# Delta rule in chunks: order of the second half's inverse loads, a staging place for tile 15, transposing copies moved to ScalarE, nine elimination rows ahead

## The edit

Four things change. (1) Tile 15 gets staging places of its own for its matrices and its diagonal blocks (`work[:, 9728:10880]`), and its waits for tile 11's stores go. (2) The two turns go from DVE to ACT: that of half 0 behind the tenth key block (n = 9), that of half 1 at i = -1 between `row_scales` and `keep_solution(0)`; SP waits for ACT's count. (3) DVE inverts nine rows of half 1 ahead of the loop (15 to 7) in place of ten, and the other six at i = -5 (rows 6, 5), -4 (4, 3), -3 (2) and -2 (1). (4) SP's order behind the stores of half 1: couplings of group 2 first, then, once the transposed inverses have landed, those of group 2 (f=1) are loaded, then attention of group 1, and only then comes the wait for the plain inverses' store.

```diff
             if n < GP:
                 return stay[:, n]
+            if n == NT - 1:
+                return work[:, 9728:10496].rearrange("p (w h t) -> p w h t", w=2, h=H)
...
+        def blocks_of(n):
+
+            if n == NT - 1:
+                return work[:, 10496:10880].rearrange("p (k c) -> p k c", k=NB)
+            return diag[:, n % ST]
...
-            sp.wait_ge(s_inv, at(INVERTED[0] + 1))
+            sp.wait_ge(s_ka, at(TURNED[0]))
             store_inverses(1, 0, nt_flat)
...
-            sp.wait_ge(s_inv, at(INVERTED[1] + 1))
+            sp.wait_ge(s_ka, at(TURNED[1]))
             store_inverses(1, 1, nt_flat)
             store_inverses(0, 1, nb_flat)
-            for f in range(2):
-                sp.wait_ge(s_inv_out[1][f], 32)
+            load_couplings(2)
+            sp.wait_ge(s_inv_out[1][1], 32)
+            load_inverses(1, 2)
             load_attention(1)
-            load_inverses(1, 2)
-            load_couplings(2)
+            sp.wait_ge(s_inv_out[1][0], 32)
             load_inverses(0, 2)
             load_inverses(1, 3)
             load_couplings(3)
...
                 act.wait_ge(s_mat, at(n + 1))
-                if n >= ST:
+                if ST <= n < NT - 1:
                     act.wait_ge(s_mat_out[n % ST], stored(n // ST))
...
+            def turn_inverses(k):
+
+                act.wait_ge(s_inv, at(INVERTED[k]))
+                act.activation(nt_flat[k].rearrange("p t (h i) -> p h t i", h=HH), nb[k].rearrange("p h i t -> p h t i"),
+                               ACT.Copy).then_inc(s_ka, 1)
...
                 keep_key_block(n)
+                if n == 9:
+                    turn_inverses(0)
...
+                if i == -1:
+                    turn_inverses(1)
                 if 0 <= i + 1 < NT:
                     keep_solution(i + 1)
...
-                if n >= GP + ST:
+                if GP + ST <= n < NT - 1:
                     dve.wait_ge(s_mat_out[v], stored(n // ST))
                     dve.wait_ge(s_dg, at(n - ST + 1))
...
-            def turn_inverses(k):
-
-                dve.wait_ge(s_inv, at(INVERTED[k]))
-                dve.tensor_tensor(nt_flat[k].rearrange("p t (h i) -> p h t i", h=HH), nb[k].rearrange("p h i t -> p h t i"),
-                                  over(over(consts[:, C_ONE:C_ONE + BL], 1, BL), 1, HH), ALU.mult).then_inc(s_inv, 1)
-
             dve.wait_ge(s_blk_in[0], XT_READ + 2 * 16 * NB)
             eliminate(0, range(BL - 1, 0, -1))
-            turn_inverses(0)
             dve.wait_ge(s_blk_in[1], XT_READ + 2 * 16 * NB)
-            eliminate(1, range(BL - 1, 5, -1))
+            eliminate(1, range(BL - 1, 6, -1))
+            later = {-5: (6, 5), -4: (4, 3), -3: (2,), -2: (1,)}
...
-                if i < 0:
-                    eliminate(1, [-i])
-                if i == 0:
-                    turn_inverses(1)
+                eliminate(1, later.get(i, ()))
```

More of the change, by code:

```diff
@@ L304, in build @@
         tmp = arena[:, 7680:7872].rearrange("p (h n) -> p h n", h=HH)
-        INVERTED = [2 + 2 * (BL - 1), 3 + 4 * (BL - 1)]
+        INVERTED = [2 + 2 * (BL - 1), 2 + 4 * (BL - 1)]
+        TURNED = [2, 3]
         s_inv = counted("dve", "inversion_step")
@@ L398, in build @@
         s_kd = counted("dve", "context_dve_step")
-        s_ka = counted("act", "context_act_step")
+        s_ka = counted("act", "context_act_step_then_inverses_turned")
         s_kp = counted("pool", "rotary_pool_step")
@@ L541, in store_matrices @@
                     sp.wait_ge(s_mat, at(n + 1))
-                    sp.dma_start(mats_dr[n], mats[:, u].rearrange("p w h t -> p (w h t)")).then_inc(s_mat_out[u], 16)
+                    sp.dma_start(mats_dr[n], mats_of(n).rearrange("p w h t -> p (w h t)")).then_inc(s_mat_out[u], 16)
                 sp.wait_ge(s_dg, at(n + 1))
-                sp.dma_start(blocks_dr[n], diag[:, u].rearrange("p k c -> p (k c)")).then_inc(s_mat_out[u], 16)
+                sp.dma_start(blocks_dr[n], blocks_of(n).rearrange("p k c -> p (k c)")).then_inc(s_mat_out[u], 16)
                 if GP <= n < 2 * GP:
@@ L1257, in stage_diagonal @@
                 act.wait_ge(s_mat, at(n + 1))
-                if n >= ST:
+                if ST <= n < NT - 1:
                     act.wait_ge(s_mat_out[n % ST], stored(n // ST))
-                act.activation(diag[:, n % ST].rearrange("p k (h t) -> p h k t", h=H),
+                act.activation(blocks_of(n).rearrange("p k (h t) -> p h k t", h=H),
                                mats_of(n)[:, 1].rearrange("p h (k t) -> p h k t", k=NB), ACT.Copy).then_inc(s_dg, 1)
```

## The computation

```
S = S * exp(g_t)
delta = (v_t - k_t . S) * b_t
S = S + k_t * delta
o_t = q_t . S
```

## Where the time went without the edit

| what | value |
|---|---|
| median of 3 runs | 578.25 us (576.12 to 583.83) |
| the profiled execution, own time | 574.96 us |
| its span | 573.1 us, mean granted TensorE clock 0.938 |
| busy in the span | PE 476.7 us, DVE 356.3, ACT 265.2, POOL 242.1 |
| the pipeline over tiles (first to last of its PE work) | 169.3 to 280.3 us of the span |

### Its profile

One profiled execution on the slowest core, in us unless ns is written; L12 is line 12 of the kernel. 1 busy time (PEld: TensorE's weight loads), 2 busy tenths in 40 slices (PEclk: granted clock), 3 DMA queues, 4 the chain that ended last, 5 costly groups with the idle time before them and its releaser, 6 DMA issues.

```text
span 573.1 us, 15162 instructions
## 1 busy us (share of the span) xinstructions
PE 476.7 (83%) x5652; PEld 346.7 (60%) x5652; DVE 356.3 (62%) x759; ACT 265.2 (46%) x661; POOL 242.1 (42%) x305
## 2 busy tenths in 40 slices
PE   5969889478589879999579999969847789999755
PEld 2434344245469879998457777644533578888644
DVE  0759468479788636667748787749401246666536
ACT  2557565535562424445456777654200034444416
POOL 0328021246116475743744546201677015555600
PEclk9989999789799979999989999989977889999969
DMA  8995000016760560103390000000232625554284
GB/s 298 305 351 29 0 0 0 2 42 238 251 123 16 122 199 18 59 3 68 93 392 24 4 2 2 3 2 0 87 109 107 248 84 165 169 170 134 84 295 163
DMA packets 65631, 63.91 MB, mean 112 GB/s; under 512 B 33289, under 2 KB 55835, under 8 KB 65435
## 3 DMA queue, kind: packets, MB, share of 16 engines
q1 hardware_dynamic: 61723, 52.22, 29.7%
q0 software_dynamic: 3840, 10.75, 5.4%
HBM read 34.73 MB, written 28.23 MB: 110 GB/s over the span
## 4 chain that ended last, share of the span: by engine, by line
PE 42%; another core or an unknown queue 28%; DVE 13%; DMA 5%; issue 4%; SPq 3%; ACT 3%; POOL 0%; POOLq 0%; ACTq 0%; DVEq 0%
PE ps L1095 8%; DVE work L1513 5%; PE ps L680 5%; PE ps L902 4%; PE ps L1110 3%; PE ps L670 3%; PE ps L883 2%; PE ps L845 2%; PE ps L868 2%; PE ps L834 2%; PE ps L856 2%; DMA work<-slots_dr 2%; PE ps L1086 2%; PE ps L822 2%
## 5 line engine op out<-in xcount | busy, mean ns | idle before, releaser
L1513 DVE SCALAR_TENSOR_TENSOR work<-ps,colp,work 96x504 f32<-96x504 f32 (+5 forms) x84 | 59.6, 729 | 22.8 <-ACT work L1166 20.8
L2076 POOL DMA_INDIRECT rows_dr<-work x48 | 45.8, 955 | 55.7 <-issue 29.7
L1095 PE MATMUL ps<-vsg,work 128*128 x192 | 51.0, 389 | 0.4 <-ACT work L1447 0.4
L680 PE MATMUL ps<-xT,front 128*96 128x512 f32 (+3 forms) x112 | 50.5, 595 | 0.0
L1999 POOL TENSOR_TENSOR arena<-front,consts 128x384 f32<-128x384 f32 x32 | 27.7, 868 | 37.2 <-DMA front<-inverse_dr 32.0
L1037 PE MATMUL ps<-xT,front 128*128 128x512 f32 x64 | 32.0, 658 | 13.0 <-DVE arena L1777 12.9
L670 PE MATMUL ps<-front,work 128*128 128x396 f32 x64 | 26.8, 568 | 15.0 <-ACT ab L1159 8.1
L2069 POOL DMA_INDIRECT slots_dr<-work,slots_i x32 | 30.9, 965 | 18.3 <-issue 9.4
L1845 DVE TENSOR_TENSOR work<-ps,xT 128x256 f32<-128x256 f32 x48 | 20.4, 425 | 28.6 <-PE ps L1095 28.6
L1095 PEld LDWEIGHTS ps<-vsg,work 128*128 128x128 f32 x192 | 33.4, 194 | 3.4 <-issue 0.7
L1453 ACT ACTIVATE work<-work 128x128 f32<-128x128 f32 x48 | 14.8, 309 | 43.6 <-DVE work L1845 34.9
(11 more groups left out here) (234 smaller groups left out, 1276.1 us busy)
## 6 DMA issues: line engine op xcount, KB each, us to landing
slots_dr<-zero SPq DMA_DIRECT2D x24, 272.0 KB, 4.0
work<-slots_dr SPq DMA_DIRECT2D x48, 136.0 KB
vsg<-wexp_dram SPq DMA_DIRECT2D x4, 1536.0 KB, 15.0
vsg<-rows_dr SPq DMA_DIRECT2D x8, 512.0 KB
blocks_dr<-work SPq DMA_DIRECT2D x16, 192.0 KB, 2.7
mats_dr<-work SPq DMA_DIRECT2D x8, 384.0 KB, 3.1
work<-mats_dr SPq DMA_DIRECT2D x3, 768.0 KB, 5.9
xT<-xt_dram SPq DMA_DIRECT2D x4, 512.0 KB, 8.2
```

Of the source, the lines that this page charges most:

```text
L680: mm = pe.matmul(ps[0:ROWS[j], BANK[j], :], wc3[:, k, CH0[j]:CH0[j] + ROWS[j]], xT3[:, k, bass.ds(g * GT, GT)], start=(k == 0), stop=(k == ...
L1095: mm = pe.matmul(ps[:, 2 + j % 2, 0:2 * F], xgT[:, j % 2, k, :], wres[:, bass.ds(e + k * 2 * F, 2 * F)], start=(k == 0), stop=(k == KD - 1))
L1513: dve.scalar_tensor_tensor(y[:, :, d:T], z[:, :, 0:T - d], taps[0:r, j, KSZ - 1 - d:KSZ - d], y[:, :, d:T], ALU.mult, ALU.add).then_inc(s_ ...
L2076: pool.indirect_dma_start(out=rows_dr, out_offset=bass.IndirectOffsetOnAxis(ap=xg[:, j % XG, S_DEST:S_DEST + 1].bitcast(U32), axis=0), in_ ...
```

## A guess before measuring

PE's chain through the tile pipeline was taken as the bound, with a hole ahead of `solve(4)`. Hole -7.7 and start with rows -0.5 gave -8.2 us, 578.25 to 570.0 us; range 566 to 575.5.

## Measured

The edit saved 0.97% of the run time.

| what | before | after |
|---|---|---|
| median | 580.86 us (576.12 to 585.24, 22 runs) | 575.61 us (570.04 to 587.20, 22 runs) |
| ratio to before | | 0.9903, 95% interval 0.9874 to 0.9931 |
| the profiled execution | 574.96 us | 576.88 us |
| its first `couple_first` to its last projection | 172.29 to 278.71 us | 171.42 to 272.57 us |

What follows compares the result with a forecast made beforehand.

Steps and rivals of the forecast that it cites:

- Faster by less than 2%: Whole kernel: forecast 570.0 us against 578.25; a time within 2% of before was given 0.84.
- the range: Whole kernel's measured time: from 566 to 575.5 us.
- The hole, -7.7: PE from `attend(3)` to `attend(4)`: POOL's load comes in time, 13.88 us becomes 6.16; -7.7 us, bounds 0 and -7.7.
- its cover: POOL ahead of PE's `solve(4)`: POOL may be late by 3.3 us for nothing.
- The turn on ACT, price 0: ACT's turn of half 1: 0.90 us, `keep_solution(0)` covered by about a quarter us; price 0, bounds -0.2 and +1.
- The start, -0.5: Start and rows together: half 0's store 0.7 us earlier, `couple_first(0)` 0.8 or more; -0.5 us, bounds +0.5 and -1.3.
- the rows (4, 3): DVE at i = -4, ahead of `add_second(0)`: two rows where one stood, taking back 0.3 to 0.5 us.
- the ninth row: Nine rows in place of ten ahead of the loop: `mask_coupled(0)`, awaited by `couple_first(0)`, 0.8 us or more earlier.
- new wait in the old place: Rival at `solve(4)`: POOL's load lands behind couplings, leaving 2 us of hole; gain 6.2, 572 us; chance 0.09.
- the lower clock that I had excluded: PE behind a 2 us hole ahead of `solve(4)`: no lower clock follows.
- More: Rival at the start: tile 15's stores move, SP's loads start 2.1 us earlier; gain 10.3, 568 us; chance 0.08.
- Slower: Rival at both ACT turns: each over 5.5 us makes the kernel slower; at 7 us, 581; chance 0.05.

Runs made afterwards that it cites:

- run 2: Changed kernel with SP's old order put back (both stores awaited, attention, POOL's load, couplings); 571.05 us, ratio 0.9898.
- run 1: Kernel before with SP's new order alone, turns on DVE and ten rows kept; 573.84 us against 577.06, ratio 0.9958.
- run 6: As run 5, with ACT's turn of half 1 moved behind `keep_solution(0)`; 571.10 us, ratio 0.9873.
- run 8: As run 5, with half 1's turn on DVE too, at the end of i = -2; 572.23 us, ratio 0.9900.
- run 4: Kernel before with tile 15's own staging places alone; 578.96 us against 577.06, ratio 1.0038.
- run 3: Changed kernel with ACT's turn of half 1 moved behind `keep_solution(0)`; 571.90 us, ratio 0.9914.
- run 5: Changed kernel without tile 15's own places and with half 0's turn on DVE again; 572.27 us against 579.18, ratio 0.9892.
- run 9: As run 6, attention group 1 and loads behind it held until `couple_second(5)` is done, rows (6, 5), (4), (3, 2), (1); 572.65 us, ratio 0.9861.
- run 7: As run 6, with couplings of group 2, attention group 1 and loads behind them held until `couple_second(5)` is done; 571.76 us, ratio 0.9898.
- Run 12: As run 6, with six more small matmuls on PE ahead of the pipeline (38 in place of 32); 572.55 us in one run.
- run 11: As run 6, with half 1's rows in the loop as (6, 5), (4), (3, 2), (1); 573.04 us, ratio 0.9885.

## Review

### Why the prediction was right, and what it missed

Faster by less than 2% came true. The 570.0 us did not: 575.61 lies 0.1 us above the range. 2.6 of the 5.6 us between them are the reference: three runs gave the kernel before 578.25, 22 gave 580.86. The rest is the gain, 8.2 forecast and 5.25 between the medians (6.14 in the two traces). In the traces 2.1 us are missing from the forecast: 1.3 by stops that no step had, 0.54 by the turn on ACT, the rest small. By the steps:

- *The hole, -7.7: right.* 13.88 us became 6.16. The working that led there held too: stores at 182.15 (7.0 us earlier; I had 7.4), couplings at 185.72 (184.3), the load for POOL at 186.79 (186 to 187.6). By the load behind another 768 KB I had 191 to 192.5; POOL went on at 193.08, 0.46 us late and later than I had, but within its cover (run 2). Here the trace agrees with the rule of the Trainium skill ("DMA: Bandwidth & Descriptors", section "Queues, rings and completion order"): in run 1 the load was issued at 193.06 behind the couplings, and POOL had it at 198.28, 5.2 us later, where the median of such loads is 2.9. It is part of why the order alone was worth only half.
- *The turn on ACT, price 0: the term that was mis-sized.* I took 0.98 ns an element from two copies, one with packed rows and one in packed runs of 16 elements, 0.90 us in all, and called `keep_solution(0)` covered by a quarter of a us. It took 1.54 and 1.57 us, and `attend(0)` came 0.54 late (the row shows 0.37 idle; PE's groups, 0.87 long and 0.70 apart, overlap by the other 0.17). The prediction had named this: 1.53 us would cost 0.4. Runs 6 and 8 confirm it: the wait goes when the turn stands behind the keep, or on DVE. The other rule of the Trainium skill that I had weighed ("SBUF — State Buffer", section "Door 1: The DMA port swizzle (why [64,N] ≈ [32,N])"), that accesses which cross to a new line pay, had led to 1.4 us and was a better guide than my slope. DVE's own turn, 1.53 us in the trace of before, was the nearest row, and I should have taken it.
- *The start, -0.5: right by two errors.* SP's store of half 0 did not come 0.7 us earlier: the loads of the blocks start later with tile 15's places than without (4.0 to 5.0 us behind the issue of the last store in the four kernels with them, 3.4 to 3.7 in the ten without). After, ACT's turn is over at 161.55, but SP is in these loads until 161.88 (156.77 + 5.11) and stores then; before, SP was free at 161.12 and waited for the turn. Why the loads start later isn't settled. POOL's start, which I had 0.3 to 0.7 us earlier, came 0.40 us later (168.75), and PE's first `couple_inverses` 0.49 later. The first `couple_first` came 0.87 us earlier all the same (0.8 forecast), since PE's wait for it fell from 2.09 to 0.73 us, and the rows (4, 3) took back 0.53 (0.3 to 0.5 forecast). Of the start and the rows together, 0.34 of 0.5 us.
- *What the ninth row is worth.* That nine rows in place of ten did this is only half shown. Runs 1 and 4 have ten rows and wait the same 0.73 us; run 3 has nine and waits 1.72. The fourteen traces sort by another number, the time from DVE's first operation on half 1 to POOL's start, which depends on when transfers land. With ten rows the wait was 2.09 us at 5.24 (before) and 0.73 at 6.15 and 6.22 (runs 1, 4). With nine it was 1.72 at 4.84 (run 3) and 0.73 in the ten others, at 5.10 to 5.51. Run 5, at 5.25, is the one to hold against before: there the row pays 1.36 us, in an execution like that of run 1 nothing; what it is worth on the median no run tells. Here luck helped the number: the profile of before was one of those in which it pays.
- *What no step had: the stop in `couple_second(5)`.* It cost 1.33 us, and another in the group at 189.61 (1.10 us long in place of 0.87) 0.23; before, there was one of 0.25. It came because the change put 768 KB of couplings and the inverses into 186 to 194 us, ahead of this place. I had looked for what the loads do to those who wait for their data, not for what they do to others.

The account from the first `couple_first` on: -7.72 for the hole, +0.53 rows, +0.54 turn, +1.33 + 0.23 - 0.25 stops, and 0.07 left over, is 5.27 us less, and with the 0.87 ahead of it 6.14.

The rivals: "new wait in the old place" happened, at 0.46 us and under cover, so it cost nothing in the full change; in run 1 it is the whole hole of 2.60 us, with the lower clock that I had excluded behind it. "More" did not: tile 15 moves nothing. "Slower" would have needed 5.5 us for a turn. None of the versions run is shown to beat the change: the ratios of 6 and 9, 0.9873 and 0.9861, have intervals that overlap with its own.

### What to carry to other kernels

When a difference rests on one execution of before, look whether other executions show the same wait. When a load comes too late, look first for who makes its data late: here the producer's earlier end alone took away all of the 7.7 us; the queue's order alone took away 3.4, and on top of the earlier end nothing. Price a permuting copy by a permuting copy, on whichever engine. And when a change gathers large transfers in a stretch, look also at engines that need none of that data: their pauses inside a group of like instructions, marked "issue", are part of the bill.

### What the runs showed of the hardware that I had not expected

**PE pauses at fixed places of its program while the DMA engines are full.** The same place stands still for longer when more is moved in the 3 us ahead of it, though not in step with it. With 310 to 342 GB/s it was 0.86, 0.87, 0.98, 1.14, 1.41, 1.96 or 2.23 us (nine kernels). With 207 to 213 GB/s it was some 0.25 to 0.32 us (before, runs 1 and 4; before and run 4 without any of the 768 KB loads, from the stores of the inverses alone). With 5 and 63 GB/s, in runs 7 and 9, it was nothing. Run 12 shows that the place is counted in instructions, and the small pause in `couple_first(5)` of runs 6, 9 and 11 stands 125 matmuls ahead of it. The reading that fits is that PE's own instructions arrive by DMA, in pieces, and that a piece comes late when other transfers share the engines. The page of the profile has such a queue, 46 packets of 16 KB in the changed kernel:

```profile
q8 instruction: 46, 0.75, 0.6%
```

In run 7's quiet window 3 GB/s over 5 us, some 15 KB, were all that moved: one such packet. The traces hold the time of each packet, and they tie the two together. In thirteen kernels and fifteen pauses, the small ones and that of run 7's `solve(5)` included, PE went on 1.2 to 1.6 us behind the end of a packet of this queue: in the changed kernel the packet ended at 194.45 and PE went on at 195.79, in run 3 at 198.30 and 199.62. In run 7 the packets of this stretch began at 186.41, 190.05 and 194.02, 3.6 and 4.0 us apart; in the changed kernel at 187.46 and 193.46, 6.0 us apart, and the late one took no longer than the others (0.99 us). In runs 7 and 9 the packet had ended 1.8 us or more before PE came to the place. So the packet starts late, and PE stands until it has landed. What a packet holds the record doesn't say; that it is the instructions behind the pause is inferred from the queue's kind and these times. The Trainium skill names refills of the sequencers' instructions as DMAs, on queue 14 ("CRC Debugging", section "Comparing the Two Runs"); here queue 14 has 22 packets and queue 8 these 46.

**The clock fell behind the longer pauses inside the pipeline.** Behind 0.86, 1.14 and 1.41 us the granted clock stayed at 1.00 (2.4 GHz); behind 1.96, 2.23 and 2.60 us the next 4.5 to 4.8 us ran at a mean of 0.62 to 0.64, most of it at 1.2 GHz, which costs 1.8 us in run 1 (10.52 - 6.16 - 2.60). PE's 2.09 us pause at the start, in the trace of before, had no such stretch behind it, and run 3's 1.72 us there had one, so the length of the pause alone does not decide.

**A far step cost ACT the same on either side.** 768 elements with a step of 384 bytes on reading took 1.54 to 1.58 us, packed reading with a step of 192 bytes on writing 1.55 (one run); by ACT's copies in packed rows and runs it would be 0.90, an estimate.
